# Layer-norm statistics by bn_stats/bn_aggr on VectorE instead of a sum on VectorE and a square-accumulate on ScalarE

## What was changed

Both layer norms get their mean and variance from VectorE alone. Eight bn_stats of 512 columns and one bn_aggr take the place of the row sum on VectorE, the Square activation with its accumulator on ScalarE, and three small VectorE operations. The square root no longer scales by 1/D. In the first stage the wait for the free xn buffer moves from the Square to the normalising activation. In the second stage the Square had used wcol[0] as scratch, so the first load of w_qa had waited for the last Square; now it waits for nothing.

```diff
+            bnst = E1(nc.sbuf_tensor("bnst", [128, 48], F32, side="right"))
...
-                v_sum = P.op("vector", lambda e, i=i: e.reduce_sum(
-                    stat[:, 0:1], xf[i][:], axis=AX.X),
-                    waits=[(f"qg{i}", qx_t)], inc="V")
-                s_ssq = P.op("scalar", lambda e, i=i, i2=i2: e.activation(
-                    xn_bf[i2][:], xf[i][:], AF.Square, accum_out=stat[:, 1:2]),
-                    waits=[(f"qg{i}", qx_t)] + list(xn_free[i2]), inc="S")
-                v1 = P.op("vector", lambda e: e.scalar_tensor_tensor(
-                    stat[:, 3:4], stat[:, 0:1], 1.0 / C.D, stat[:, 0:1],
-                    ALU.mult, ALU.mult), waits=[("V", v_sum)], inc="V")
-                v2 = P.op("vector", lambda e: e.tensor_scalar(
-                    stat[:, 2:3], stat[:, 0:1], 1.0 / C.D, None, ALU.mult),
-                    inc="V")
-                v3 = P.op("vector", lambda e: e.tensor_tensor(
-                    stat[:, 4:5], stat[:, 1:2], stat[:, 3:4], ALU.subtract),
-                    waits=[("S", s_ssq)], inc="V")
+                for g in range(C.D // 512):
+                    P.op("vector", lambda e, i=i, g=g: e.bn_stats(
+                        bnst[:, 6 * g:6 * g + 6],
+                        xf[i][:, 512 * g:512 * g + 512]),
+                        waits=[(f"qg{i}", qx_t)], inc="V")
+                v_ag = P.op("vector", lambda e: e.bn_aggr(
+                    stat[:, 0:2], bnst[:, 0:6 * (C.D // 512)]),
+                    waits=[("S", prev_norm[0])], inc="V")
                 s_sd = P.op("scalar", lambda e: e.activation(
-                    stat[:, 3:4], stat[:, 4:5], AF.Sqrt, scale=1.0 / C.D,
-                    bias=C.EPS_LN), waits=[("V", v3)], inc="S")
+                    stat[:, 3:4], stat[:, 1:2], AF.Sqrt,
+                    bias=C.EPS_LN), waits=[("V", v_ag)], inc="S")
                 v5 = P.op("vector", lambda e: e.reciprocal(
                     stat[:, 5:6], stat[:, 3:4]),
-                    waits=[("S", s_sd), ("S", prev_norm[0])], inc="V")
+                    waits=[("S", s_sd)], inc="V")
                 v6 = P.op("vector", lambda e: e.scalar_tensor_tensor(
-                    stat[:, 6:7], stat[:, 2:3], -1.0, stat[:, 5:6],
+                    stat[:, 6:7], stat[:, 0:1], -1.0, stat[:, 5:6],
                     ALU.mult, ALU.mult), inc="V")
                 s_norm = P.op("scalar", lambda e, i=i, i2=i2: e.activation(
                     xn_bf[i2][:], xf[i][:], AF.Identity,
                     scale=stat[:, 5:6], bias=stat[:, 6:7]),
-                    waits=[("V", v6)], inc="S")
+                    waits=[("V", v6)] + list(xn_free[i2]), inc="S")
...
-                s_ssq = P.op("scalar", lambda e, i=i: e.activation(
-                    wcol[0][:], xf2[i][:], AF.Square, accum_out=stat2[:, 1:2]),
-                    waits=[(f"qg{i}", qx_t)], inc="S")
...
+                for g in range(C.D // 512):
+                    P.op("vector", lambda e, i=i, g=g: e.bn_stats(
+                        bnst2[:, 6 * g:6 * g + 6],
+                        xf2[i][:, 512 * g:512 * g + 512]),
+                        waits=[(f"qg{i}", qx_t)], inc="V")
+                v_ag = P.op("vector", lambda e: e.bn_aggr(
+                    stat2[:, 0:2], bnst2[:, 0:6 * (C.D // 512)]),
+                    waits=[("S", prev_norm2[0])], inc="V")
...
-                wcol0_ssq[0] = s_ssq
+                wcol0_ssq[0] = v6
...
-            wcol_free = [(("S", wcol0_ssq[0]),), ()]
+            wcol_free = [(), ()]
```

More of the change, by code:

```diff
@@ L437, in build_program @@
             stat2 = E2(nc.sbuf_tensor("p2stat", [128, 8], F32, side="right"))
+            bnst2 = E2(nc.sbuf_tensor("p2bnst", [128, 48], F32, side="right"))
             qct_ps = [E2(nc.psum_tensor(f"qctps{i}", [128, 512], F32))
@@ L469, in emit_ln2 @@
                     waits=xf_free[i], inc=f"qg{i}", incn=16)
-                v_sum = P.op("vector", lambda e, i=i: e.reduce_sum(
-                    stat2[:, 0:1], xf2[i][:], axis=AX.X),
-                    waits=[(f"qg{i}", qx_t)], inc="V")
-                s_ssq = P.op("scalar", lambda e, i=i: e.activation(
-                    wcol[0][:], xf2[i][:], AF.Square, accum_out=stat2[:, 1:2]),
-                    waits=[(f"qg{i}", qx_t)], inc="S")
-                v1 = P.op("vector", lambda e: e.scalar_tensor_tensor(
-                    stat2[:, 3:4], stat2[:, 0:1], 1.0 / C.D, stat2[:, 0:1],
-                    ALU.mult, ALU.mult), waits=[("V", v_sum)], inc="V")
@@ L485, in emit_ln2 @@
+                v_ag = P.op("vector", lambda e: e.bn_aggr(
+                    stat2[:, 0:2], bnst2[:, 0:6 * (C.D // 512)]),
+                    waits=[("S", prev_norm2[0])], inc="V")
                 s_sd = P.op("scalar", lambda e: e.activation(
-                    stat2[:, 3:4], stat2[:, 4:5], AF.Sqrt, scale=1.0 / C.D,
-                    bias=C.EPS_LN), waits=[("V", v3)], inc="S")
+                    stat2[:, 3:4], stat2[:, 1:2], AF.Sqrt,
+                    bias=C.EPS_LN), waits=[("V", v_ag)], inc="S")
@@ L488, in emit_ln2 @@
                 P.op("vector", lambda e: e.reciprocal(
                     stat2[:, 5:6], stat2[:, 3:4]),
-                    waits=[("S", s_sd), ("S", prev_norm2[0])], inc="V")
+                    waits=[("S", s_sd)], inc="V")
                 v6 = P.op("vector", lambda e: e.scalar_tensor_tensor(
-                    stat2[:, 6:7], stat2[:, 2:3], -1.0, stat2[:, 5:6],
+                    stat2[:, 6:7], stat2[:, 0:1], -1.0, stat2[:, 5:6],
                     ALU.mult, ALU.mult), inc="V")
                 v6_of2[t] = v6
-                wcol0_ssq[0] = s_ssq
+                wcol0_ssq[0] = v6
```

## The program it belongs to

```python
def _layernorm(x, axis=-1, eps=1e-5):
    m = jnp.mean(x, axis=axis, keepdims=True)
    v = jnp.var(x, axis=axis, keepdims=True)
    return (x - m) / jnp.sqrt(v + eps)

# x: (2, 4096, 4096) f32; H = 4096, 32 heads, QR = 1536, KVR = 512, RD = 64
xn = _layernorm(x)
q_c = rmsnorm(xn @ w_qa, g_qa);  q = q_c @ w_qb            # per head: 128 nope + 64 rope
kv  = xn @ w_kva;  k_c, k_rope = kv[..., :512], kv[..., 512:]
k_c = rmsnorm(k_c, g_kva);  kst = k_c @ w_kvb              # per head: 128 k_nope + 128 v
attn = softmax(q @ k.T * 192 ** -0.5) @ v @ w_o            # rope on q_rope and k_rope
x = x + attn + einsum('bti,oi->bto', xn, U * S[None, :] @ V.T)
```

## Where the time went without the edit

| | |
|---|---|
| time, median of 3 | 6516.25 us (6510.13 to 6972.67) |
| the profiled execution | 6516.25 us, span of its slowest core 6514.5 us |
| spans of the 8 cores | 6488.1 to 6514.5 us |
| busy over the span | TensorE 77%, VectorE 26%, ScalarE 32%, GpSimd 2% |
| chain that ended last | TensorE 71%, VectorE 15%, ScalarE 6%, issue 5%, DMA 2% |
| first stage (to about 1103 us) | TensorE busy 174.2 us of the 300 us from 400 to 700, granted clock 0.67 |
| layer norm of the second stage (1103 to about 1245 us) | from 1103 to 1240: TensorE busy 38.6 of 137 us, clock 0.50 |

### One profiled run, no edit

How to read it: one execution, slowest core, us unless ns; L and a number is a source line. 1 busy time by engine, 2 the same in 40 slices (tenths; PEclk the granted TensorE clock), 3 DMA queues, 4 the chain that set the end, 5 groups by cost and what they waited for, 6 DMA issues and landing times.

```text
span 6514.5 us, 71473 instructions; the slowest of 8 cores (6488.1 to 6514.5 us)
## 1 busy us (share of the span) xinstructions
PE 4993.0 (77%) x23300; PEld 2154.7 (33%) x23300; DVE 1661.9 (26%) x2262; ACT 2085.5 (32%) x2747; POOL 136.7 (2%) x152
## 2 busy tenths in 40 slices
PE   3555554588788878888788878887888878877999
PEld 1222222233333333333333333333333333323444
DVE  2333333412222222222222222222222222221111
ACT  2333332300344334433344334433344334430000
POOL 0000000000000000000000000000000000000000
PEclk8666666699788878888788878888888878888999
DMA  5111111464000000000000000000000000016563
GB/s 90 33 33 33 34 26 26 55 63 50 6 6 9 8 6 6 6 11 6 6 6 11 6 6 6 6 11 6 6 6 11 6 6 6 6 16 122 120 121 88
DMA packets 217797, 176.43 MB, mean 27 GB/s; under 512 B 138400, under 2 KB 191648, under 8 KB 212208
## 3 DMA queue, kind: packets, MB, share of 16 engines
q0 software_dynamic: 196432, 138.30, 15.5%
q1 hardware_dynamic: 21024, 33.57, 1.7%
HBM read 293.04 MB, written 16.78 MB: 48 GB/s over the span
## 4 chain that ended last, share of the span: by engine, by line
PE 71%; DVE 15%; ACT 6%; issue 5%; DMA 2%; DVEq 1%; ACTq 0%; POOL 0%; POOLq 0%
PE avps L898 7%; PE sps L911 7%; PE sps L919 7%; PE lps L891 7%; PE outps L1054 7%; PE kvps L350 5%; PE kxps L708 4%; PE sps L768 4%; PE kxps L734 4%; PE sps L758 4%; DVE lrec_bf L948 3%; PE qctps L556 3%; PE trps L318 2%; DVE stat L272 2%; PE sps L852 2%
## 5 line engine op out<-in xcount | busy, mean ns | idle before, releaser
L927 ACT ACTIVATE PT<-sps,bias_col 128x512 bf16<-128x512 f32 x2048 | 1408.3, 688 | 825.2 <-PE sps L919 787.8
L911 PE MATMUL sps<-qnopeT,knopeT 128*128 128x512 bf16 x2048 | 844.3, 412 | 0.0
L898 PE MATMUL avps<-PT,V1h 128*128 128x512 bf16 x2048 | 811.9, 396 | 34.3 <-DVE oT L966 34.3
L919 PE MATMUL sps<-qropeM,ropeP 65*128 65x512 bf16 x2048 | 837.2, 409 | 0.3 <-DVE bias_col L880 0.3
L891 PE MATMUL lps<-PT,ones_bf 128*65 128x512 bf16 x2048 | 808.9, 395 | 0.0
L318 PE MATMUL trps<-ident_bf,xn 128*128 128x128 bf16 x1024 | 243.1, 253 | 492.7 <-DVE xnTt L327 314.5
L948 DVE RECIPROCAL lrec_bf<-lps 1x512 bf16<-1x512 f32 x64 | 214.1, 3346 | 996.4 <-PE avps L898 962.3
L1054 PE MATMUL outps<-wo,oT 128*128 128x512 bf16 x2048 | 463.0, 385 | 0.0
L718 DVE CAST knopeT<-kxps 128x512 bf16<-128x512 f32 x256 | 177.1, 692 | 1069.0 <-PE kxps L708 1061.8
L790 ACT ACTIVATE sq<-qnopeT 128x512 bf16<-128x512 bf16 x64 | 40.3, 630 | 1218.4 <-DVE qnopeT L779 1197.0
L852 PE MATMUL sps<-sq,ones_bf 128*65 128x512 bf16 x256 | 155.8, 609 | 351.4 <-DVE mrow L865 194.5
(11 more groups left out here) (133 smaller groups left out, 4000.1 us busy)
## 6 DMA issues: line engine op xcount, KB each, us to landing
xf<-x POOLq DMA_DIRECT2D x32, 1024.0 KB, 9.9
wo<-w_o POOLq DMA_DIRECT2D x8, 4096.0 KB, 32.8
wqb<-w_qb POOLq DMA_DIRECT2D x32, 576.0 KB, 6.7
xres<-x SPq DMA_DIRECT2D x64, 256.0 KB, 3.6
out<-stage SPq DMA_DIRECT2D x64, 256.0 KB, 2.3
wcol<-w_qa POOLq DMA_DIRECT2D x12, 1024.0 KB, 10.2
p2xf<-x POOLq DMA_DIRECT2D x8, 1024.0 KB, 8.4
wcol<-V POOLq DMA_DIRECT2D x8, 1024.0 KB, 10.2
```

The source lines that it names most:

```text
L898: e.matmul(av_ps[:], V1h[:, j * 128:(j + 1) * 128], PT[sb][:], start=(j == 0), stop=(j == C.KS - 1), skip_group_check=True),
L911: P.op("tensor", lambda e, ks=ks, sb=sb, qc=qc: e.matmul(s_ps[sb][:], knopeT[:, ks * 128:(ks + 1) * 128], qnopeT[:, qc * 512:qc * 512 + 51 ...
L919: e.matmul(s_ps[sb][:], ropeP[:, ks * 128:(ks + 1) * 128], qropeM[:, qc * 512:qc * 512 + 512], start=False, stop=True),
L927: e.activation(PT[sb][:], s_ps[sb][:], AF.Exp, scale=C.SCALE, bias=bias_col[:]),
```

## Forecast, written ahead of the run

In the first stage VectorE was taken to set the pace, with TensorE waiting for statistics and normalisation. 39 us more there less 10 us in the second stage gave 29 us more: 6545 us, range 6510 to 6585 us.

## On the chip

The kernel now needs 0.85% more time.

The changed kernel takes 1.0085 times the time of the kernel before, 95% interval 1.0072 to 1.0097: 6516.25 us times 1.0085 is 6571.6 us, 55 us more.

A forecast was written before the change was run, and what follows sets the result against it.

The forecast's parts named there:

- The Square: First stage, ScalarE: it ends long before the 4.42 us row sum, so taking it away frees nothing there.
- A bn_stats was priced like a cast of 512 columns: Layer norm statistics on VectorE: 0.69 us each, next operation after 0.79 us, so eight take 6.3 us.
- bn_aggr was put at 0.2 us: Layer norm statistics on VectorE: bn_aggr on 48 columns takes 0.2 us, making 6.5 us with the eight bn_stats.
- The tail up to the normalisation: First stage, after the statistics: the operations up to the normalisation keep their time, no change.
- The sum per tile: First stage: new statistics 6.5 us against 5.27 us, 1.3 us more a tile, about 39 us over 31 tiles.
- The second stage: Its layer norm: Square on the path, 8.0 us becomes 6.5, saving 1.45 us on each of 7 tiles, about 10 us.
- The earlier load of w_qa: Second stage, product with w_qa: it waits for the last transposes, so loading earlier saves nothing.
- The way to the other side: Both stages: bn_stats at 0.58 us apart, statistics 4.9 us, 0.4 and 3.1 us less a tile, kernel about 6485 us.

## Looking back

### Why the prediction was right, and its size half of what came

The measured time, about 6570 us, lies in the range of 6510 to 6585 us, and the change made the kernel slower, as forecast. But 29 us were forecast and 55 us came, so the range was met with a mechanism that was right and a size that was half.

The main cause: in the first stage the statistics of the next tile stand in front of this tile's evictions on VectorE, and TensorE waits for them. Eight bn_stats and a bn_aggr make the path from the start of the statistics to the normalisation 8.09 us long instead of 6.49, and the slow part of the product on TensorE adds 0.55 us, so a tile takes 34.14 us instead of 32.07 and the first stage ends 62.9 us later. With the old statistics put back in the first stage alone, the kernel took 6501.32 us, 7 us less than the kernel before measured beside it (6507.50 to 6508.39 us), and the tiles 32.07 us. With six bn_stats instead of eight, which leaves out the last 1024 columns, the path is 6.28 us and the tile 31.79 us.

**The Square was said to be worth nothing in the first stage.** Right. In the tile shown it had ended at 705.42 us and the row sum at 707.92 us, and 148 us less of work on ScalarE over the kernel bought next to nothing there: with six bn_stats, where the path is 0.21 us shorter than the old one, the tile is 0.28 us shorter.

**A bn_stats was priced like a cast of 512 columns: 0.69 us, the next start after 0.79 us.** Right: 0.694 us in the trace, and eight take 6.27 us. The row sum of the same 4096 columns takes 4.42 us. If a column costs a bn_stats what it costs a row sum, the rest is fixed time of an instruction, now paid eight times, and the gaps of 0.10 us between them; no run has a bn_stats of another width to show it. The Trainium skill, page "VectorE: DVE Perf Modes", section "The TRN2 errata — SBUF-src ops pay a fixed extra latency per instruction", has the same of operations that read SBUF: one large tile pays the fixed time once, many small ones pay it each. The trace fits that, with 8 times 0.694 = 5.6 us of busy time against 4.42.

**bn_aggr was put at 0.2 us.** Too low: it took 0.37 us on 48 columns. It starts 0.1 us after the last bn_stats, so the statistics end 6.75 us after they began, not 6.5, which is 8 us over 31 tiles.

**The tail up to the normalisation was said to be unchanged.** True to a few hundredths. But in 15 places VectorE stood still for 0.46 us between the first and the second bn_stats of a tile, where 0.10 us is usual, some 5 us in all. Each of these pauses comes 128 VectorE records after the one before, with a packet on the queue of instructions behind it, and the kernel before has the same pauses at scattered places. That they lie on the path in every second tile is an accident of 64 records a tile; with nine bn_stats a tile, and 67 records, the statistics held a single one.

**The sum per tile was taken as the change of the statistics alone, 1.3 us, and so the product with w_kva as fixed.** This is the step that failed in size: the product was put at no change, and it grew by 0.55 us a tile. That product starts at 1.2 GHz and ends at 2.4 GHz, and how much of it is slow depends on when, after its start, the clock rises. It took 10.07 us on average before and 10.62 us after, 17 us over 31 tiles. Two kernels show that this is a matter of step and not of anything in the new instructions. With a ninth bn_stats a tile the path grew by another 0.62 us and the tile stayed at 34.14 us: the rises stayed 34.1 us apart, and the product, which started later against them, had a slow part of 3.7 us instead of 4.7. With seven bn_stats the tile fell by 1.44 us for 0.96 us of path. So the step from 8 to 9 bn_stats cost nothing, and that from 7 to 8 cost one and a half times its length. The Trainium skill, page "TensorE: Matmul & The Clock Gate", section "Part 1: The HAM clock gate", has the activity watched on a free-running schedule that doesn't start anew with the kernel, so that the matmul at which the rise comes varies. The traces agree in this: in the kernel before, with tiles of 31.1 to 33.1 us, the rises lay 30.7 or 34.1 us apart and never between, so they do not simply follow the start of the product, which was slow for 3.0 us in one tile and 5.5 us in the next. What it would give for tiles in step with it the page doesn't say.

**The second stage was to give 10 us back.** It gave 7.5 (128.7 to 121.2 us), and 7 in the kernel that has only this part of the change. The mechanism was right: the Square stood behind the normalisation of the tile before on ScalarE. Seven tiles gained 1.3 us each instead of 1.45, for bn_aggr's sake, and the first tile, which has no normalisation ahead of it, became 1.5 us longer (5.43 to 6.90 us from the first statistics to the square root), which the sum left out.

**The earlier load of w_qa was said to save nothing.** Right. In both kernels TensorE stood idle for 1.01 us until the last eviction of the transposes and began the product with w_qa 0.15 us after it had ended, so the product waited for that and not for the load.

**The way to the other side, a bn_stats cheaper than a cast,** needed 0.58 us from one bn_stats to the next. It was 0.79 us. (Its terms add up to 6483 us, put there at about 6485.)

The terms add up: the path of the statistics 1.60 us a tile with the pauses, the product 0.55 us, the rest of the tile 0.08 us less, together 2.07 us a tile. Over the first stage that is 62.9 us, since the last tile, with no further statistics in it, grew by only 0.5 us. Less 7.5 us in the second stage, it is 55 us.

### What to carry to other kernels

Moving work from an engine with time to spare to the one whose path the tile waits for costs its whole length: of two paths that run side by side only the longer one counts, and here the shorter one was emptied and the longer one made longer. One instruction over 4096 columns took 4.42 us where eight over 512 each took 6.27 us, so price the pieces with their gaps before cutting. And where TensorE works in bursts with idle time between, a burst that spans the rise of the clock isn't a fixed term: compare its duration over several neighbouring tiles. Here 0.62 us more of path cost nothing and 0.96 us more cost 1.44 us, so one experiment of a us or so does not give the slope.

### What was not expected of the hardware

The length of a tile can lock to the clock. With paths of 8.09 and 8.71 us the tile was 34.14 us both times; with 6.28, 6.49 and 7.13 us it was 31.79, 32.07 and 32.70 us, with single tiles of before between 31.1 and 33.1 us. In step, 0.62 us of additional work a tile on the critical path were free. Why rises 30.7 and 34.1 us apart occurred and none in between was not pursued.

The pauses of VectorE keep their own count. Between two bn_stats of the first stage the trace shows 15 with eight bn_stats a tile, two with seven, one with nine and none with six. In the changed kernel they are 128 VectorE records apart without exception, each with one packet of 8192 bytes on the instruction queue behind it, so whether a tile pays for them depends on how many records it has. That the loading of instructions is the cause is inferred from this and was not tested by a run.
